# Feed-forward of a gated cross-attention block as 24 block matrix products of seven sub-products each

### What is the reference?

```python
# x (4, 512, 1024), ctx (4, 64, 1024), all float32
def xattn(query, kv):                       # 32 heads, 8 key/value groups, head size 128
    q = query @ Wq + bq; k, v = split(kv @ Wkv + bkv)
    o = softmax(q k^T / sqrt(128)) v
    return o @ Wo + bo

def ffn(x):                                 # w12 (2048, 1024), w3 (1024, 1024)
    x12 = x @ w12.T + b12
    x1, x2 = split(x12, 2)                  # gate, linear: 1024 units each
    return (silu(x1) * x2) @ w3.T + b3

x = x + tanh(g_xattn) * xattn(layernorm(x), ctx)
x = x + tanh(g_ffn)   * ffn(layernorm(x))
```

### What was edited?

Each 2x2 block product of the feed-forward (contraction of 1024 as two halves of 512, 2 x 128 rows by 2 x 512 columns) is made from seven sub-products of 12 instructions (4 contraction tiles x 3) in place of eight, with sums of the left blocks (VectorE), sums of the right blocks (GpSimd, stored in memory, for tokens in the attention and for w3 in blocks 8 to 11) and sums of the products (a ScalarE copy of a bank, then a VectorE addition). The left operand is split for each block, the right one for each of three generations of eight blocks: hidden units of pass 0, hidden units of pass 1, output. Hidden units go to memory (h_scratch) and come back as left operands. Two sets of three banks alternate between blocks. The second layer norm's tokens go as raw float32 (x2s), in another order of tiles; VectorE no longer makes their low parts. Removed lines of the old feed-forward are cut below.

```diff
 M0_SLOTS = 5
-W12_RING = 3
-RES = 3
+L2_ORDER = (0, 2, 1, 3)
+L2_STEPS = (3, 4, 7, 8)
+GENS = 3
+GEN = 8
+BLOCKS = GENS * GEN
+HC = MC // 2
+L_SLOTS = 12
+R_SLOTS = 9
+RES = 8
+PRODUCTS = 7
+L_PLACE = (0, 1, 4, 5, 6, 2, 3)
+RAW_LEFT = (0, 1, 5, 6)
+R_SPLIT = {(0, "start"): 4, (0, "first"): 5, (0, "mixed"): 6}
+for _g in range(1, GENS):
+    R_SPLIT.update({(GEN * _g - 2, "second"): 7 * _g, (GEN * _g - 2, "third"): 7 * _g + 1,
+                    (GEN * _g - 1, "second"): 7 * _g + 2, (GEN * _g - 1, "third"): 7 * _g + 3,
+                    (GEN * _g, "start"): 7 * _g + 4, (GEN * _g, "first"): 7 * _g + 5, (GEN * _g, "mixed"): 7 * _g + 6})
+LATE_TOKENS = {(1, 0): 0, (1, 2): 2, (3, 0): 1, (3, 2): 3}
 
 
...
@@ -230,8 +254,7 @@
         v_raw = at("v_raw", [P, KC, HID], F32, 112 * KB)
         acc = [at(f"acc{s}", [P, T, HID], F32, (128 + 16 * s) * KB) for s in range(2)]
         x_norm = at("x_norm", [P, 2, HID], F32, 160 * KB)
-        x2s_hi = at("x2s_hi", [P, MC, P], F32R, 168 * KB)
-        x2s_lo = at("x2s_lo", [P, MC, P], F32R, 172 * KB)
+        x2s = at("x2s", [P, 2, 2, HC, P], F32, 168 * KB)
         probs = at("probs", [P, 3, NK], F32, 176 * KB)
         pt_hi = at("pt_hi", [P, 2, KC, P], F32R, 182 * KB)
...
+        l_at = [128 + 4 * s for s in range(4)] + [96 + 4 * s for s in range(4)] + [176 + 4 * s for s in range(4)]
+        l_hi = [at(f"l_hi{s}", [P, HC, P], F32R, l_at[s] * KB) for s in range(L_SLOTS)]
+        l_raw = [at(f"l_raw{s}", [P, HC, P], F32, (l_at[s] + 2) * KB) for s in range(L_SLOTS)]
+        l_lo = [at(f"l_lo{s}", [P, HC, P], F32R, (l_at[s] + 2) * KB) for s in range(L_SLOTS)]
+        r_at = (112, 0, 16, 64, 80, 32, 48, 160, 144)
+        r_hi = [at(f"r_hi{s}", [P, HC, HALF], F32R, r_at[s] * KB) for s in range(R_SLOTS)]
+        r_raw = [at(f"r_raw{s}", [P, HC, HALF], F32, (r_at[s] + 8) * KB) for s in range(R_SLOTS)]
+        r_lo = [at(f"r_lo{s}", [P, HC, HALF], F32R, (r_at[s] + 8) * KB) for s in range(R_SLOTS)]
+        w3_mix = at("w3_mix", [P, 6, HALF], F32, 48 * KB)
+        resid = at("resid", [P, RES, HALF], F32, 64 * KB)
+        c12_sb = at("c12_sb", [P, HALF], F32, 192 * KB)
+        c22_sb = at("c22_sb", [P, HALF], F32, 194 * KB)
+        c11_sb = at("c11_sb", [P, HALF], F32, 196 * KB)
 
         top = [202 * KB]
 
...
@@ -310,20 +329,23 @@
         wide = ps_w + ps_t[1:] + ps_o
         on = lambda turn: wide[BANK[turn]]
 
+        block_banks = ((ps_s[0], ps_s[1], ps_t[1]), (ps_o[0], ps_o[1], ps_t[0]))
         kv_dram = nc.dram_tensor("kv_scratch", (2, GROUPS, P, CTX), F32, kind="Internal").ap()
         m_dram = nc.dram_tensor("m_scratch", (BATCH - 1, SG, P, SH, MC, KEYS), F32, kind="Internal").ap()
         v_dram = nc.dram_tensor("v_scratch", (BATCH - 1, SG, KC, P, HID), F32, kind="Internal").ap()
         sb_dram = nc.dram_tensor("sb_scratch", (BATCH, SG, 2, GH, KEYS), F32, kind="Internal").ap()
         x1_dram = nc.dram_tensor("x1_scratch", (BATCH * SEQ, HID), F32, kind="Internal").ap()
-        x2_dram = nc.dram_tensor("x2_scratch", (BATCH, 2, T, P, MC, P), F32, kind="Internal").ap()
+        r_dram = nc.dram_tensor("r_scratch", (GENS, PRODUCTS, P, HC, HALF), F32, kind="Internal").ap()
+        h_dram = nc.dram_tensor("h_scratch", (PASSES, 2, T, P, FC, P), F32, kind="Internal").ap()
...
@@ -453,8 +486,30 @@
         def value_group(sg, k):
             return sg * SH // GH + 2 * k // GH
 
+        def left_slot(blk, j):
+            return (PRODUCTS * blk + L_PLACE[j]) % L_SLOTS
+        def free_left(eng, blk, j):
+            n = PRODUCTS * blk + L_PLACE[j] - L_SLOTS
+            if n >= 0:
+                eng.wait_ge(product_done, PRODUCTS * (n // PRODUCTS) + L_PLACE.index(n % PRODUCTS) + 1)
+        def wait_x2_mixed(eng, pairs):
+            eng.wait_ge(b11_out, 32 * pairs)
+            eng.wait_ge(b21_out, 16 * pairs)
+            eng.wait_ge(b12_out, 16 * pairs)
+            eng.wait_ge(b22_out, 32 * pairs)
+            eng.wait_ge(t1_out, 16 * pairs)
+        def out_tile(blk, r):
+            p, u, k = (blk - 2 * GEN) // 4, (blk - 2 * GEN) // 2 % 2, blk % 2
+            return 2 * p + k, 2 * u + (0, 0, 1, 1)[r], (0, 1, 1, 0)[r]
+        def resid_number(blk, r):
+            return 4 * (blk - 2 * GEN) + r
 
         def wait_m_stored(eng):
             for s in range(M_SLOTS):
@@ -621,89 +676,92 @@
                     for t in range(T):
                         load_x(b + 1, t)
 
...
+            wait_x2_mixed(sp, 2 * (BATCH - 1))
+            load_right(0)
             sp.wait_ge(s_ready, NS)
+            for n in range(1, 5):
+                load_right(n)
             wait_made(sp, ("A", NS - 1, 1))
             sp.wait_ge(s_free, NS)
+            load_right(5)
+            load_left(1)
+            load_right(6)
+            for blk in range(1, BLOCKS):
+                if blk + 1 < BLOCKS:
+                    load_left(blk + 1)
+                if blk == 5:
+                    wait_x2_mixed(sp, 2 * BATCH)
+                    load_right(7)
+                    for t in range(T):
+                        sp.wait_ge(x1_stored[t], 16 * BATCH)
+                    load_right(8)
+                if GEN <= blk < GEN + HC:
+                    if blk == GEN:
+                        sp.wait_ge(product_done, PRODUCTS * GEN)
+                    load_w3_mix(blk - GEN)
+                if blk == 2 * GEN - 3:
+                    sp.wait_ge(w3_mix_out, 32 * HC)
+                    load_right(14)
+                    load_right(15)
+                if blk % GEN == GEN - 1 and blk + 1 < BLOCKS:
+                    for j in range(2, PRODUCTS):
+                        load_right(PRODUCTS * ((blk + 1) // GEN) + j)
+                if blk == 2 * GEN - 1:
+                    sp.wait_ge(product_done, PRODUCTS * blk + 6)
+                if 2 * GEN - 1 <= blk < BLOCKS - 1:
+                    load_resid(blk + 1)
 
         @block.gpsimd
         def _(pool):
@@ -729,13 +787,51 @@
...
 
-            def store_x2(b, t):
-                pool.wait_ge(dve_turn, DVE_TURN[("L2", b, t, 1)])
-                pool.dma_start(x2_dram[b, 0, t], x2s_hi[:, :, :].bitcast(F32)).then_inc(x2_stored, 16)
-                pool.dma_start(x2_dram[b, 1, t], x2s_lo[:, :, :].bitcast(F32)).then_inc(x2_stored, 16)
+            def mix_x2(b, k):
+                m, p = 2 * b + k, b // 2
+                cols = slice((b % 2 * 2 + k) * P, (b % 2 * 2 + k + 1) * P)
+                b11, b21, b12, b22 = x2s[:, 0, 0], x2s[:, 0, 1], x2s[:, 1, 0], x2s[:, 1, 1]
+                pool.wait_ge(act_turn, ACT_TURN[("L2", b, k + 2, 1)])
+                pool.dma_start(r_dram[p, 0, :, :, cols], b11).then_inc(b11_out, 16)
+                pool.dma_start(r_dram[p, 4, :, :, cols], b22).then_inc(b22_out, 16)
+                if m >= 1:
+                    pool.wait_ge(t1_out, 16 * m)
+                nc.gpsimd.tensor_tensor(t1_sb[:, :, :], b12, b11, ALU.subtract).then_inc(x2_mixed, 1)
+                nc.gpsimd.tensor_tensor(b12, b22, b12, ALU.subtract).then_inc(x2_mixed, 1)
+                pool.dma_start(r_dram[p, 1, :, :, cols], b21).then_inc(b21_out, 16)
+                pool.wait_ge(x2_mixed, 4 * m + 2)
+                pool.dma_start(r_dram[p, 2, :, :, cols], t1_sb[:, :, :]).then_inc(t1_out, 16)
+                pool.dma_start(r_dram[p, 5, :, :, cols], b12).then_inc(b12_out, 16)
+                pool.wait_ge(b11_out, 32 * m + 16)
+                nc.gpsimd.tensor_tensor(b11, b22, t1_sb[:, :, :], ALU.subtract).then_inc(x2_mixed, 1)
+                pool.wait_ge(x2_mixed, 4 * m + 3)
+                pool.dma_start(r_dram[p, 3, :, :, cols], b11).then_inc(b11_out, 16)
+                pool.wait_ge(b22_out, 32 * m + 16)
+                nc.gpsimd.tensor_tensor(b22, b21, b11, ALU.subtract).then_inc(x2_mixed, 1)
+                pool.wait_ge(x2_mixed, 4 * m + 4)
+                pool.dma_start(r_dram[p, 6, :, :, cols], b22).then_inc(b22_out, 16)
+            def mix_w3(c):
+                b11, b12, b21, b22, t1, t2 = [w3_mix[:, n, :] for n in range(6)]
+                pool.wait_ge(w3_mix_in, 16 * (c + 1))
+                if c >= 1:
+                    pool.wait_ge(w3_mix_out, 32 * c)
+                nc.gpsimd.tensor_tensor(t1, b12, b11, ALU.subtract).then_inc(w3_mixed, 1)
+                nc.gpsimd.tensor_tensor(b12, b22, b12, ALU.subtract).then_inc(w3_mixed, 1)
+                pool.wait_ge(w3_mixed, 4 * c + 1)
+                nc.gpsimd.tensor_tensor(t2, b22, t1, ALU.subtract).then_inc(w3_mixed, 1)
+                pool.wait_ge(w3_mixed, 4 * c + 3)
+                nc.gpsimd.tensor_tensor(b21, b21, t2, ALU.subtract).then_inc(w3_mixed, 1)
+                pool.dma_start(r_dram[2, 2:4, :, c, :].rearrange("j p n -> p j n"), w3_mix[:, 4:6, :])\
+                    .then_inc(w3_mix_out, 16)
+                pool.wait_ge(w3_mixed, 4 * c + 4)
+                pool.dma_start(r_dram[2, 5:7, :, c, :].rearrange("j p n -> p j n"), w3_mix[:, 1:3, :])\
+                    .then_inc(w3_mix_out, 16)
 
             scale_bo(1)
```

(309 more changed lines are left out.)

329 lines of the change are left out of this document (69 added, 260 removed).

### Where does the old version spend its time?

One profiled execution on the slowest core, in us unless ns is written; L12 is line 12 of the kernel. 1 busy time (PEld: TensorE's weight loads), 2 busy tenths in 40 slices (PEclk: granted clock), 3 DMA queues, 4 the chain that ended last, 5 costly groups with the idle time before them and its releaser, 6 DMA issues.

```text
span 1581.7 us, 18594 instructions
## 1 busy us (share of the span) xinstructions
PE 1568.7 (99%) x7360; PEld 1246.3 (79%) x7360; DVE 851.4 (54%) x1285; ACT 489.3 (31%) x728; POOL 221.1 (14%) x256
## 2 busy tenths in 40 slices
PE   9999999999999999999999999999999999999999
PEld 9955666666588888888888888888888888888887
DVE  5445445545598777987778886753222212222121
ACT  5533323323344422543233442223222101212110
POOL 1333222222212300113002120003000000000000
PEclk9999999999999999999999999999999999999999
DMA  9677857576633453316423443174311492111132
GB/s 366 233 245 246 263 186 233 177 221 228 226 140 113 174 206 114 113 74 226 150 103 114 145 188 140 39 202 172 134 40 47 147 294 104 43 51 41 47 128 85
DMA packets 106517, 245.14 MB, mean 155 GB/s; under 512 B 10048, under 2 KB 44992, under 8 KB 104896
## 3 DMA queue, kind: packets, MB, share of 16 engines
q1 hardware_dynamic: 79136, 157.96, 30.8%
q0 software_dynamic: 22400, 77.61, 13.0%
q10 hardware_dynamic: 4896, 8.39, 1.4%
HBM read 157.91 MB, written 86.02 MB: 154 GB/s over the span
## 4 chain that ended last, share of the span: by engine, by line
PE 95%; DMA 3%; DVE 1%; ACT 0%; issue 0%; SPq 0%; POOL 0%; ACTq 0%; POOLq 0%
PE ps_s L783 11%; PE ps_s L785 11%; PE ps_s L784 11%; PE ps_o L783 10%; PE ps_o L785 10%; PE ps_o L784 10%; PE ps_t L784 3%; PE ps_t L783 3%; PE ps_t L785 3%; PE ps_w L838 3%; PE ps_o L826 3%; PE ps_w L826 2%; PE ps_o L838 2%; PE ps_w L783 2%; PE ps_w L785 2%; PE ps_w L784 2%
## 5 line engine op out<-in xcount | busy, mean ns | idle before, releaser
L783 PE MATMUL ps_o<-v_hi,pt_hi 128*128 128x512 f32 x512 | 205.5, 401 | 1.2 <-DVE v_stage L1318 1.2
L783 PE MATMUL ps_s<-m_hi,x_hi 128*128 128x512 f32 x512 | 200.6, 392 | 0.4 <-DVE m_lo L1293 0.4
L785 PE MATMUL ps_o<-v_hi,pt_lo 128*128 128x512 f32 x512 | 200.1, 391 | 0.0
L785 PE MATMUL ps_s<-m_hi,x_lo 128*128 128x512 f32 x512 | 199.5, 390 | 0.0
L784 PE MATMUL ps_o<-v_lo,pt_hi 128*128 128x512 f32 x512 | 199.5, 390 | 0.0
L784 PE MATMUL ps_s<-m_lo,x_hi 128*128 128x512 f32 x512 | 199.3, 389 | 0.0
L1399 DVE TENSOR_TENSOR w_lo<-w_raw,w_hi 128x1024 fp32r<-128x1024 f32 x32 | 39.2, 1225 | 149.6 <-ACT w_hi L1099 149.6
L783 PEld LDWEIGHTS ps_s<-m_hi,x_hi 128*128 128x128 f32 x512 | 96.1, 188 | 29.9 <-issue 9.7
L785 PEld LDWEIGHTS ps_o<-v_hi,pt_lo 128*128 128x128 f32 x512 | 96.1, 188 | 21.1
L785 PEld LDWEIGHTS ps_s<-m_hi,x_lo 128*128 128x128 f32 x512 | 96.1, 188 | 20.1
L783 PEld LDWEIGHTS ps_o<-v_hi,pt_hi 128*128 128x128 f32 x512 | 96.2, 188 | 20.0 <-issue 2.0
(11 more groups left out here) (164 smaller groups left out, 2849.4 us busy)
## 6 DMA issues: line engine op xcount, KB each, us to landing
v_scratch<-v_stage POOLq DMA_DIRECT2D x96, 256.0 KB, 5.6
m_raw<-m_scratch SPq DMA_DIRECT2D x12, 2048.0 KB, 7.9
v_raw<-v_scratch SPq DMA_DIRECT2D x12, 2048.0 KB, 9.9
w_raw<-w SPq DMA_DIRECT2D x44, 512.0 KB, 3.8
m_scratch<-m_stage POOLq DMA_DIRECT2D x48, 384.0 KB, 5.6
wo_ring<-wo SPq DMA_DIRECT2D x32, 512.0 KB, 5.7
wq_ring<-wq_t SPq DMA_DIRECT2D x24, 512.0 KB, 4.3
acc<-x SPq DMA_DIRECT2D x16, 512.0 KB, 11.4
```

Of the source, the lines that this page charges most:

```text
L783: pe.matmul(ps, w_hi_ap, m_hi_ap, start=first, stop=False)
L785: return pe.matmul(ps, w_lo_ap, m_hi_ap, start=False, stop=final)
```

### How fast was the old version?

| | |
|---|---|
| time, median of three | 1587.62 us |
| the profiled execution: time, span | 1584.05 us, 1581.7 us |
| TensorE matmul busy | 1568.7 us (99%), 7360 instructions |
| TensorE weight load busy | 1246.3 us (79%) |
| VectorE busy | 851.4 us (54%), 1285 instructions |
| ScalarE busy | 489.3 us (31%), 728 instructions |
| GpSimd busy | 221.1 us (14%), 256 instructions |
| the chain that ended last | TensorE 95%, DMA 3%, VectorE 1% |
| memory traffic | 157.91 MB read, 86.02 MB written |

### What did the forecast say?

TensorE was taken to bound the feed-forward. From 1587.6 us, minus 65 for removed matmuls, plus 8 for two operand changes, 2 for the entry and 1 for the last sum, gives 1533.6 us; predicted 1534 us, range 1525 to 1551.

### What happened to the run time?

Change in run time: -1.7%.

The changed kernel takes 1560.64 us (median of four, 1559.47 to 1560.82) against 1587.14 us for the kernel before (the median with one more execution than the 1587.62 us at the start). The ratio is 0.983, with a 95% interval of 0.9813 to 0.9847: about 26.5 us faster. The prediction was 1533.6 us, so half of the forecast gain is missing. The profiled execution of the changed kernel took 1559.47 us and has a span of 1557.3 us (1584.05 and 1581.7 us before).

What follows compares the result with a forecast made beforehand.

Steps and rivals of the forecast that it cites:

- The saving: Feed-forward on TensorE: 2016 matmuls in place of 2304, the 288 removed at 0.227 us each saving 65 us.
- VectorE's load in a block: Each feed-forward block: VectorE's sums, remainders and results take 13 to 15 us, which fits in TensorE's 19.1 us.
- The changes of the right operands: Where a generation of right operands changes: splitting brings 18 to 22 us against 19.1, costing 4 us at each of two changes.
- the memory round trip: Hidden units through memory in the feed-forward: it has a generation's time for most blocks and costs nothing.
- The entry: Entering the feed-forward: 2 us more than the 1 to 2 us lost there in the kernel before.
- The end: After the last product: one more sum, where one result of 0.75 us followed before, costing 1 us.
- The attention: GpSimd's sums in the attention run beside a busy TensorE and cost nothing.

### Why was the prediction wrong on the size and right on the direction?

The main cause of the measured outcome is twofold. 288 fewer matmuls at 0.227 us take 65 us off the engine that bounds the kernel. About 37 us of that is lost again, not in the 24 blocks as such but in block 0 and around the two points at which the right operands change: what the distances between matmuls in the feed-forward have beyond the usual 0.2267 us (extra distance) was 39.6 us against 2.6 before. With the right operands of the first eight blocks used throughout, their later loads and splits left out, the kernel took 1531.12 us, 29.5 less than the 1560.64 of the changed kernel, which puts a price on the two changes of operands.

**The saving.** The prediction took 65 us from 288 matmuls at the pace of the kernel before. That held: between the changes of operands TensorE ran 443 matmuls in 100 us, as before.

**VectorE's load in a block.** It put 13 to 15 us of VectorE's time into a block of 19.1 us and concluded that this fits. VectorE was busy for 64.2 us in 100 us, 12.2 us per block, and TensorE did not wait in these stretches. This step held.

**The changes of the right operands: the term that was mis-sized.** The prediction named the place and part of the mechanism (copies and sums behind splits in their engines' order), and gave it 4 us each, 8 us together. The price was 16.3 and 12.1 us by the distances in the trace, 28.4 together, and 29.5 us by the run without them. It counted how much work VectorE has in such a block, 18 to 22 us, and took the overhang over the 19.1 us of TensorE. But amount was not the main cost: with all of VectorE's work kept and three edits made together, 4.2 us were left at the two changes. Three things cost, and each was cleared or lessened by an edit that removes no work from VectorE:

- Order. The seventh right operand was split behind the mixing of the next block's left operand, which is needed later. Split first, on ScalarE and VectorE together, the kernel took 1546.45 us, 14.2 us less, and the waits of 7.8, 4.8 and 2.9 us ahead of the seventh sub-product shrank to 0.5 us or less.
- A store turned into a wait. ScalarE's copies of two banks go to the tiles from which the hidden units of the block before are still being stored. The prediction let the memory round trip cost nothing, having looked only at when the hidden units are read again, a generation later, and not at when their tile comes free. Beside five loads of 1 MB the store landed after 13.2 us. In the kernel that leaves these loads out it landed after 5.2 us in the same stretch. With tiles of their own for the hidden units the kernel took 1549.45 us, 11.2 us less, although the store was about as slow as before (12.5 us).
- GpSimd beside VectorE. In block 0 two additions of GpSimd stretched a mixing of 0.69 us to 2.76 and two splits of 1.28 us to 3.94, and in block 8 its sums of w3 stretched two splits of 2.36 us to 4.08. The prediction weighed only GpSimd's sums in the attention, against a busy TensorE, and not its work in these two blocks beside VectorE, whose instructions it delays. With GpSimd's work moved one block later the kernel took 1551.94 us, 8.7 us less.

**The entry.** The prediction gave the entry into the feed-forward 2 us more than before. Extra distance in block 0 was 10.6 us, against 2.6 in the whole feed-forward before. Order and GpSimd are the causes there too: TensorE waited 7.65 us for one operand, and with all three edits 3.2 us were left up to 1092 us.

**The clock.** It was not in the sum at all. TensorE had six waits of 2.5 to 7.65 us. During or just after five of them the granted clock went to its lower level (0.50, 1.2 GHz), and matmuls started 0.43 us apart for seven to thirteen instructions; after the sixth, 3.0 us in block 15, it stayed at 1.00. In the five places this adds up to 8.7 us of the 39.6. It follows from the waits: with all three edits the clock stayed at 1.00 in the same stretches.

**The end.** One more us was predicted for the additional sum. From the start of the last matmul to the end it was 3.7 us before and 4.5 after, 0.8 more. This step held.

**The attention.** The prediction let GpSimd's sums of the tokens cost nothing there. The feed-forward's first matmul started 2.9 us later than before (1052.79 against 1049.93 us), a term that the sum did not have. But 2.7 us of that were lost in the first 205 us, before GpSimd's first token sum at 535.6 us, so these sums are not its cause, and the step held to about 0.1 us. In the profiles of four variants the first matmul started 2.7 to 3.3 us later than before, and in that of the three edits together 1.1. Each is one execution, and what delays the first 205 us stays open.

In spans the sum with what was measured is 1581.7 - 65.3 + (39.6 - 2.6) + 2.9 + 0.8 = 1557.1 us, against 1557.3. The two profiled executions differ by 24.6 us and the medians by 26.5.

With the three edits together the kernel took 1529.55 us, 31.1 us less than the changed kernel and within 5 us of the predicted 1533.6. That closeness says nothing for the prediction's 8 us, as this is another kernel, with 4.2 us at the changes. The gain that was forecast was there to be had; order, one shared tile and GpSimd's timing gave half of it away. What remains open is the 10.0 us of extra distance that this variant still has. TensorE waits longest there for ScalarE's copies, 4.9 us, and that was not taken apart.

The stretching by GpSimd is what the Trainium skill describes in "SBUF — State Buffer", section "Who interferes with whom": a VectorE instruction with two inputs in SBUF contends with a GpSimd instruction that reads SBUF, and this contention is an exclusive lock. This trace agrees: GpSimd's addition ran from 1068.35 to 1071.11 us, and VectorE's mixing, begun at 1068.89, ended at 1071.65, 0.54 us after it. By the same section the order of issue decides which of the two is blocked. The rows do not bear that out each time: with the seventh right operand split first, a mixing begun at 1073.28 us, 0.41 us ahead of GpSimd's addition at 1073.69, took 3.33 us in place of 0.69 all the same (GpSimd's times are rough in the profile).

### What carries over to other kernels?

When a change cuts the work of the bounding engine, count the helpers' work per stretch, but price the seams by order: for each operand ask what stands ahead of it in its engine's queue, and for each tile that is written again, when the transfer that reads it lands while the largest loads run. Spare time of an engine does not settle it: in the three stretches with waits of 2 to 8 us VectorE was idle for 17 to 27% of the time. Free a copy's target from a store by a tile of its own, and keep GpSimd's elementwise work away from the blocks in which VectorE is on the path.

### What did the runs show of the hardware that was not expected?

- A small store can take longer than a large load beside it: 256 KB stores took 13.2 us to landing beside five 1 MB loads of another queue (7.7 us each), and 5.2 us in the kernel that leaves these loads out.
- A GpSimd addition of 128x1024 float32 took 2.4 to 2.8 us and held up VectorE's two-input instructions by 2.1 and 2.6 us (0.69 to 2.76 and 3.33 us). VectorE's instruction ended 0.54 to 0.56 us after GpSimd's.
- The length of one wait did not settle what the clock did. A wait of TensorE of about 2.6 us in block 7 was followed by a mean granted clock of 0.62 over the next 4.2 us, with matmuls 0.43 us apart in place of 0.227. With GpSimd's work moved later, a wait of 1.9 us in block 15 was followed by seven such matmuls, and in the changed kernel one of 3.0 us in the same place by none.
